# Splitting the last block's Wx products of a recurrent kernel into parts of twelve and of four steps

**Profile.** How to read it: one execution, slowest core, us unless ns; L and a number is a source line. 1 busy time by engine, 2 the same in 40 slices (tenths; PEclk the granted TensorE clock), 3 DMA queues, 4 the chain that set the end, 5 groups by cost and what they waited for, 6 DMA issues and landing times.

```text
span 1154.8 us, 65950 instructions
## 1 busy us (share of the span) xinstructions
PE 1141.2 (99%) x29092; PEld 906.2 (78%) x29092; DVE 727.5 (63%) x2830; ACT 507.1 (44%) x1545; POOL 772.2 (67%) x637
## 2 busy tenths in 40 slices
PE   7999999999999999999999999999999999999998
PEld 4578888888888888888888888888888888888875
DVE  6766666666666666666666666666666666665543
ACT  2444444445444445444445444445444445344431
POOL 1687666777667777667777667777667777667731
PEclk8999999999999999999999999999999999999999
DMA  9422222222222222222222222222222222211111
GB/s 200 79 58 63 65 56 66 68 68 64 61 58 65 66 71 63 63 59 63 70 69 61 63 60 61 71 68 61 67 58 59 72 69 61 65 33 40 40 34 45
DMA packets 148909, 74.60 MB, mean 65 GB/s; under 512 B 15884, under 2 KB 147088, under 8 KB 148624
## 3 DMA queue, kind: packets, MB, share of 16 engines
q1 hardware_dynamic: 147672, 69.16, 24.3%
q10 hardware_dynamic: 952, 1.23, 0.5%
HBM read 36.77 MB, written 33.55 MB: 61 GB/s over the span
## 4 chain that ended last, share of the span: by engine, by line
PE 94%; DVE 3%; POOL 1%; ACT 1%; DMA 1%; issue 0%; ACTq 0%; DVEq 0%
PE z L875 38%; PE xw_ps L799 28%; PE y_ps L799 27%; POOL x_t L408 1%; DMA w_sb<-in_L_cond_weight_dram 1%; DVE h_t L613 1%; DVE xmax L503 0%; ACT w_sb L321 0%; DVE w_lo L709 0%; POOL x_lo L412 0%; DVE x_t L482 0%; ACT x_hi L335 0%; ACT x_s L338 0%; POOL wx_lo L402 0%; DVE wtop_c L680 0%
## 5 line engine op out<-in xcount | busy, mean ns | idle before, releaser
L875 PE MATMUL z<-wh_sb,h_t 128*32 128x128 f32 x16384 | 554.8, 273 | 1.8 <-DVE h_t L613 0.7
L875 PEld LDWEIGHTS z<-wh_sb,h_t 128*32 128x32 f32 x16384 | 493.7, 110 | 74.8 <-issue 9.0
L613 DVE STREAM_TRANSPOSE h_t<-w_sb 128x64 f32<-128x64 f32 x1022 | 189.7, 224 | 406.5 <-ACT w_sb L321 406.5
L321 ACT ACTIVATE w_sb<-z 128x64 f32<-128x64 f32 x1024 | 173.4, 221 | 584.2 <-PE z L875 580.9
L412 POOL TENSOR_TENSOR x_lo<-x_s,x_hi 128x512 f16<-128x512 f32 x124 | 144.3, 1164 | 179.4 <-ACT x_s L338 179.4
L408 POOL TENSOR_TENSOR x_t<-yd,x_t 128x512 f32<-128x512 f32 x128 | 163.5, 1278 | 119.7 <-DVE yd L572 119.6
L799 PE MATMUL y_ps<-xs_hi,w_hi 128*32 128x512 f16 x2176 | 224.8, 379 | 0.0
L432 POOL TENSOR_TENSOR o_r<-w_sb,xs 128x512 f32<-128x512 f32 x128 | 164.8, 1298 | 69.6 <-ACT w_sb L321 61.0
L799 PE MATMUL xw_ps<-x_hi,wx_lo 128*32 128x512 f16 x1984 | 211.3, 379 | 0.0
L799 PE MATMUL xw_ps<-x_hi,wx_hi 128*32 128x512 f16 x1984 | 211.3, 379 | 0.0
L799 PE MATMUL xw_ps<-x_lo,wx_hi 128*32 128x512 f16 x1984 | 211.3, 379 | 0.0
(11 more groups left out here) (83 smaller groups left out, 887.6 us busy)
## 6 DMA issues: line engine op xcount, KB each, us to landing
out_dram<-o_r SPq DMA_DIRECT2D x508, 64.0 KB, 1.8
x_in<-in_x_dram SPq DMA_DIRECT2D x448, 64.0 KB, 2.2
x_in<-in_x_dram SPq DMA_DIRECT2D x12, 256.0 KB, 7.3
x_in<-in_x_dram SPq DMA_DIRECT2D x8, 128.0 KB, 6.3
w_sb<-in_L_cond_weight_dram ACTq DMA_DIRECT2D x4, 256.0 KB, 6.5
wx_sb<-in_L_cond_Wx_dram SPq DMA_DIRECT2D x4, 256.0 KB, 8.1
wh_sb<-in_L_cond_Wh_dram SPq DMA_DIRECT2D x4, 256.0 KB, 7.2
out_dram<-o_r SPq DMA_DIRECT2D x3, 48.0 KB
```

The costliest lines, as they stand in the source:

```text
L321: nc.scalar.activation(h_rows(t // QT)[:, row + at:row + at + PW], z[t % 2][:, at:at + PW], ACT.Tanh).then_inc(h_done, 1)
L613: nc.vector.transpose(h_t[:, t, PC * part:PC * part + PC].rearrange("p c b -> p (c b)"), h_rows(t // QT)[:, row:row + PW]).then_inc(h_turn ...
L875: mm = nc.tensor.matmul(z[t % 2][G * j:G * j + G, 0:128], h_t[:, (t - 1) % STEPS, k], wh_sb[:, k, 128 * j:128 * j + 128], start=False, sto ...
```

**Timings so far.**

| what | value |
|---|---|
| median of 3 runs | 1156.61 us (1156.43 to 1157.27) |
| profiled execution | 1156.89 us, span 1154.8 us |
| TensorE matmul busy | 1141.2 us, 99% of the span |
| VectorE / ScalarE / GpSimd busy | 727.5 / 507.1 / 772.2 us |
| chain that ended last, by engine | PE 94%, DVE 3%, POOL 1%, ACT 1% |
| its largest lines | z 38%, xw_ps 28%, y_ps 27% |

**Computes.**

```python
ys = cond / sqrt(512)
d = rsqrt(einsum('bi,io->bo', ys * ys, w0 * w0) + 1e-8)
x = x + einsum('bsi,io->bso', x * ys[:, None, :], w0) * d[:, None, :]
xw = einsum('ntd,dh->nth', x, Wx) + b
h = cond
for t in range(512):
    h = tanh(xw[:, t] + h @ Wh)
    out[:, t] = x[:, t] + h
```

**Patch.** The last block's Wx products are made in two parts. The first, of twelve steps (384 columns), is made in the window of block 30, where all sixteen steps (512 columns) were made. The second, of four steps (128 columns), is called block 32 (`NB`): it is made in the window of block 31, at five tiles a step, and its tiles stand where filler tiles stood. ScalarE's bias and VectorE's turn of it come after steps 6, 7, 8 and 10 of the last block, and the seed of its step 12 waits for them.

```diff
--- before.py
+++ after.py
@@ -193,6 +193,9 @@
         def live(m):
             return 0 <= m < NB
 
+
+        LATE_AT = [6, 7, 8, 10]
+
         def after(eng, semaphore, count):
             if count > 0:
                 eng.wait_ge(semaphore, count)
@@ -214,6 +217,22 @@
         def maxed(m):
 
             return m if m <= 2 else 2 + HALF + STEPS * (m - 3)
+
+
+
+        LATE = STEPS - QT
+
+        def steps_of(m):
+            return slice(0, STEPS) if m < NB - 1 else slice(0, LATE) if m == NB - 1 else slice(LATE, STEPS)
+
+        def cols_of(m):
+            return slice(B * steps_of(m).start, B * steps_of(m).stop)
+
+        def size_of(m):
+            return cols_of(m).stop - cols_of(m).start
+
+        def x_block(m):
+            return min(m, NB - 1)
 
 
 
@@ -344,10 +363,11 @@
                     nc.scalar.activation(xwb_t[:, c % 2], xw_ps[c % 3][:, :], ACT.Identity,
                                          bias=bias_t[:, c, 0:1]).then_inc(xwb_done, 1)
                     return
+                size, held = size_of(m), x_block(m)
                 if c == 0:
-                    act.wait_ge(xw_down_done, m)
-                nc.scalar.activation(xwb_t[:, c % 2], xw_ps[c % 3][:, :], ACT.Identity, bias=bias_t[:, c, 0:1],
-                                     scale=xw_down[:, m % 2:m % 2 + 1]).then_inc(xwb_done, 1)
+                    act.wait_ge(xw_down_done, held)
+                nc.scalar.activation(xwb_t[:, c % 2, 0:size], xw_ps[c % 3][:, 0:size], ACT.Identity, bias=bias_t[:, c, 0:1],
+                                     scale=xw_down[:, held % 2:held % 2 + 1]).then_inc(xwb_done, 1)
 
             def window(n):
                 ahead, nxt = n + 2, n + 1
@@ -362,6 +382,8 @@
                         xs_high(ahead, t - 10)
                     if live(nxt) and t in (10, 11, 12, 13):
                         add_bias(nxt, t - 10)
+                    if n == NB - 1 and t in LATE_AT:
+                        add_bias(NB, LATE_AT.index(t))
 
             act.wait_ge(w0_in, NJ * DMA)
             for k in range(NC):
@@ -574,8 +596,8 @@
 
             def turn_xwb(m, c):
                 dve.wait_ge(xwb_done, NC * m + c + 1)
-                nc.vector.transpose(xwb[:, m % 2, :, G * c:G * c + G],
-                                    xwb_t[:, c % 2].rearrange("p (t b) -> p t b", b=B)).then_inc(xwb_turned, 1)
+                nc.vector.transpose(xwb[:, x_block(m) % 2, steps_of(m), G * c:G * c + G],
+                                    xwb_t[:, c % 2, 0:size_of(m)].rearrange("p (t b) -> p t b", b=B)).then_inc(xwb_turned, 1)
 
             def turn_x1(m, q):
                 dve.wait_ge(x1_done, NC * m + NC)
@@ -588,6 +610,8 @@
             def seed(n, t):
                 if t == 0:
                     dve.wait_ge(xwb_turned, NC * n + NC)
+                if n == NB - 1 and t == LATE:
+                    dve.wait_ge(xwb_turned, NC * NB + NC)
                 if STEPS * n + t < 2:
                     dve.wait_ge(z_marked, 2)
                 else:
@@ -624,6 +648,8 @@
                         turn_x1(nxt, 0)
                     if live(nxt) and t in (11, 12, 13, 14):
                         turn_xwb(nxt, t - 11)
+                    if n == NB - 1 and t in LATE_AT:
+                        turn_xwb(NB, LATE_AT.index(t))
                     if live(ahead):
                         if t == 0:
                             top_spread(ahead)
@@ -834,7 +860,7 @@
 
             def xw_chunks(m):
                 for c, k in XW_PARTS:
-                    ps = xw_ps[c % 3]
+                    ps, at = xw_ps[c % 3][:, 0:size_of(m)], cols_of(m)
                     if k == 0:
                         after(pe, xwb_done, NC * m + XW_FREE[c])
                     if m == 0:
@@ -850,16 +876,16 @@
                         yield
                         continue
                     if c == 0:
-                        pe.wait_ge(x1_hi_done, NC * (m - 1) + k + 1)
+                        pe.wait_ge(x1_hi_done, NC * (x_block(m) - 1) + k + 1)
                         if m == 1:
                             pe.wait_ge(wx_lo_done, k + 1)
-                    tile(ps, wx_lo, x1_hi[:, k], c, k, k == 0, False)
+                    tile(ps, wx_lo, x1_hi[:, k, at], c, k, k == 0, False)
                     yield
-                    tile(ps, wx_hi, x1_hi[:, k], c, k, False, False)
+                    tile(ps, wx_hi, x1_hi[:, k, at], c, k, False, False)
                     yield
                     if c == 0:
-                        pe.wait_ge(x1_lo_done, NC * (m - 1) + k + 1)
-                    mm = tile(ps, wx_hi, x1_lo[:, k], c, k, False, k == NC - 1)
+                        pe.wait_ge(x1_lo_done, NC * (x_block(m) - 1) + k + 1)
+                    mm = tile(ps, wx_hi, x1_lo[:, k, at], c, k, False, k == NC - 1)
                     if k == NC - 1:
                         mm.then_inc(xw_done, 1)
                     yield
@@ -889,6 +915,7 @@
                 mm.then_inc(xtop_summed, 1)
 
             PASSES = 6
+            LATE_PASSES = 5
             WARM = 3
 
             def keep_warm(count):
@@ -903,6 +930,8 @@
                     yield from xw_chunks(nxt)
                 if live(ahead):
                     yield from y_chunk(ahead, 0)
+                if n == NB - 1:
+                    yield from xw_chunks(NB)
 
             def window(n):
                 products = fill(n)
@@ -911,7 +940,7 @@
                     if t == 2 and live(n + 2):
                         top_sum(n + 2)
                     filled = 0
-                    while filled < PASSES and next(products, True) is None:
+                    while filled < (PASSES if n < NB - 1 else LATE_PASSES) and next(products, True) is None:
                         filled += 1
                     if filled < WARM and t < STEPS - 1:
                         keep_warm(WARM - filled)
```

**Effect.** Change in run time: -0.22%.

The changed kernel takes 1154.43 us (median of 18 runs, 1153.15 to 1154.97), the kernel before 1157.12 us in the same comparison (18 runs). The ratio is 0.9978, with a 95% interval of 0.9971 to 0.9984. That is 2.5 us less, between 1.9 and 3.4, and faster by slightly more than 0.2% of the time at the middle of the interval. The span of the profiled execution went from 1154.8 to 1152.4 us.

A forecast was written before the change was run, and what follows sets the result against it. TensorE was taken to bound block 30's window and the recurrence's own path the last block. From 1156.6 us, less 2.6 us for narrower fills, plus 0.1 us for collisions, it predicted 1154.1 us, range 1153.5 to 1157.0.

The forecast's parts named there:

- 8 x 0.32 = 2.6 us: Block 30's window: the gain from eight Wx fills, each cut from 1.29 to about 0.97 us.
- small collisions: A possible cost of 0.1 us, named after the last block's costs without a stated place.
- 0.97 us of filling: Block 30's window: a 384-column fill just exceeds the 0.91 us hidden, so TensorE still sets steps of 1.84 us.
- the recurrence's pace: Last block, first ten steps: even at 27 ns a matmul, 20 narrow matmuls take 0.54 us, within 0.91 us.
- only its turns: Last block, VectorE's fullest step: turns of x1, 0.67 us, and h, 0.37 us, leave room for one small turn.
- The strongest way to a slower kernel: Last block: at half clock ten steps take 0.87 us longer each, giving 1162.7 us; slower overall had chance 0.22.

**Why the prediction was right: the gain came from narrower fills where TensorE was the bound.**

**The main cause.** The kernel went from 1157.12 to 1154.43 us because the eight Wx fills in block 30's window (24 matmuls each, between two recurrences) have 384 columns in place of 512. TensorE bounds that window: it was busy for all 17.34 us of the stretch with these fills, and the stretch fell to 14.84 us. Each fill fell from 1.29 to 0.97 us. With these narrower fills alone, and the other four steps' Wx products left out, the kernel took 1154.45 us, and its trace has the same 31.21 us in that window as the changed kernel. With full fills and the four steps' products made a second time in the last block, it took 1157.0 us against 1156.94 us for the kernel before in that comparison. So the whole gain is the columns that left block 30's window, and their new place is free.

**The sum of the gain.** The prediction took 8 x 0.32 = 2.6 us, less 0.1 us for small collisions. The trace shows 2.50 us in that window (33.71 to 31.21 us), and the last block unchanged (26.80 and 26.79 us). The forecast of 1154.1 us was 0.3 us below the measured median, and that is two small errors that partly cancel. The forecast started from a kernel before of 1156.61 us, the median of three runs, where the median of eighteen is 1157.12 us, 0.5 us higher; and the medians differ by 2.69 us, 0.2 us more than the forecast gain of 2.5 us and within the interval of 1.9 to 3.4 us.

**The fills stay just above the floor.** Where the recurrence's own path (its matmuls, the tanh, the turn of h) bounds a step, the step takes 1.79 us, of which TensorE's own matmuls take 0.87 us; so about 0.91 us of filling is hidden. The prediction said that 0.97 us of filling lies a little above that, so that nothing of the cut is lost. The steps of 1.85 us in the trace, above the 1.79 us of a step bounded by the path, bear that out. With fills of 256 columns, and the rest of the last block's Wx products left out, the kernel reached only 1153.9 us, 3.0 us under before (1.7 to 4.3), where falling with the columns would have given 5.2 us: in its trace the path bounds the steps at 1.78 us.

**The small collision.** A loss of up to 0.1 us had been allowed for without a place. The trace has one of about 0.05 us: one recurrence in the window takes 0.92 us of the chain instead of 0.87. ScalarE's timeline shows what lies ahead of it, first in the kernel after, then the same tanh in the kernel before:

```profile
1106.13 0.72 ACT L354 ACTIVATE x_hi<-x_t,x_up 128x512 f16<-128x512 f32 x1 [0.41 <-POOL x_t L430]
1106.76 0.71 ACT L357 ACTIVATE x_s<-x_t,x_up 128x512 f32<-128x512 f32 x1
1107.37 0.32 ACT L340 ACTIVATE w_sb<-z 128x64 f32<-128x64 f32 x2
```

```profile
1107.75 0.34 ACT L321 ACTIVATE w_sb<-z 128x64 f32<-128x64 f32 x2 [0.40 <-PE z L875]
```

After, the tanh (w_sb) starts only as ScalarE's conversion of the layer's output x1 (x_s) ends. Before, ScalarE had 0.40 us to spare ahead of it. That reading comes from the traces; no run moved the conversion.

**The second part was priced too high.** The second part is the last four steps' products, made in narrow tiles in the last block, five tiles or 20 matmuls a step. The prediction bounded these by the recurrence's pace, 27 ns a matmul and 0.54 us in all. The bound was twice the measured cost: five tiles start 0.055 us apart, so 20 matmuls take about 0.27 us of issue. Nothing hung on it, as either lies under 0.91 us. VectorE had room as well, though the prediction counted only its turns (transposes) and not the seed of z, a copy. In the fullest step its timeline has the turn of x1 at 0.67 us, the new turn of xwb at 0.27 us, the copy at 0.30 us, and still 0.30 us of idle time before the next turn of h:

```profile
1140.36 0.67 DVE L605 STREAM_TRANSPOSE xs<-x_t 128x512 f32<-128x512 f32 x1
1140.95 0.27 DVE L599 STREAM_TRANSPOSE xwb<-xwb_t 128x128 f32<-128x128 f32 x1
1141.25 0.30 DVE L619 COPY z<-xwb 128x128 f32<-128x128 f32 x1
1141.85 0.37 DVE L637 STREAM_TRANSPOSE h_t<-w_sb 128x64 f32<-128x64 f32 x2 [0.30 <-ACT w_sb L340]
```

**The clock did not fall.** The strongest way to a slower kernel that the prediction named was a granted clock of 0.50 in ten steps of the last block, 1162.7 us, because the narrow tiles stream fewer columns than the fillers. The trace of the changed kernel has 1.00 there, with TensorE busy 13.49 of 17.86 us. Even with the four steps' products left out and nothing at all between the recurrences of the last block the clock stayed at 1.00, at 1.08 us busy in a step of 1.79 us, and the kernel took 1154.78 us. The Trainium skill (TensorE: Matmul & The Clock Gate, section "What's actually happening") says that activity releases a throttle which is the default state. The trace of the kernel before agrees with the release: the granted clock read 0.50 early in the kernel, after 5.51 us in which TensorE waited for weights, still 0.50 while TensorE was busy again, and then 1.00.

```profile
12.00:14.00 2.00, 2.00 (x24) 1.12 (x20) 2.00 (x4) 1.78 (x4) 0.00 (x0) 0.50 1.20 192
...
16.00:18.00 2.00, 2.00 (x52) 1.34 (x45) 1.49 (x5) 1.15 (x2) 0.00 (x0) 1.00 1.15 200
```

That the throttled state is the default is not shown by a run here. In every stretch read in which recurrences came each 1.79 us, the clock was 1.00.

**What to carry to other kernels.**

Where one stretch is bounded by an engine's throughput and the next by a dependent chain, work that is first needed late in the second stretch can be split off and made in that chain's gaps: the gain is what leaves the first stretch, and here the new place cost nothing. Cut the first stretch's step only down to the chain's own step time, which is read off a stretch without fill (1.79 us here); columns taken out beyond that gave little more here (2.8 us with 256 columns, by the traces, against 2.5 us with 384). Work placed for a throttle's sake should be tried without it, by the granted clock of that very stretch: here the fillers of the last block were not needed.

**What the runs showed of the hardware that was not expected.**

- Float16 matmuls of 128 columns, four to a tile on the four groups of array columns, start 0.055 us apart per tile in the changed kernel, about 14 ns a matmul, weight loads included; the float32 matmuls of the recurrence of the same width take 0.87 / 32 = 27 ns.
- With nothing between the last block's recurrences, the granted clock stayed at 1.00 for 27 us (1120.45 to 1147.40), with TensorE busy 1.08 us in a step of 1.79 us; the forecast had counted fewer streamed columns as a danger.
